# New beat tables for the fill of attention, the result's high parts one beat later and the norm's shift two beats sooner

## The edit

The tables for the first, the steady and the last sequences place some quarters in other beats; the order of the units is the same. The first line of each pair below is one (group, key tile). `HIGH_AT` moves ScalarE's copy of the finished result of a group (`attn_high`) from beat 12 to beat 13 of the next group. `SHIFT_AT` moves the small ScalarE operation `shift_of`, which waits for GpSimd's `scaled_mean`, from beat 54 to beat 52 of a sequence. No instruction is added or removed.

```diff
 FILL = {
-    (0, 0): ("Q3a", "Q3b", "Q3c", "Q3d T0"),
+    (0, 0): ("Q3ab", "", "Q3c", "Q3d T0"),
     (0, 1): ("", "", "VT", ""),
     (0, 2): ("T1", "T2", "", ""),
     (0, 3): ("", "T3", "Ka", ""),
-    (1, 0): ("Kb", "", "Kc", "Kd O0abc"),
-    (1, 1): ("O0d", "", "O1a", "O1b"),
-    (1, 2): ("", "O1c", "O1d Q0ab", "Q0c"),
-    (1, 3): ("Q0d", "", "O2a", ""),
+    (1, 0): ("Kbc", "", "Kd O0a", "O0bcd"),
+    (1, 1): ("", "", "O1a", ""),
+    (1, 2): ("O1b", "O1c", "O1d Q0a", ""),
+    (1, 3): ("Q0bc", "Q0d", "", "O2a"),
     (2, 0): ("O2b", "O2c", "", "O2d"),
-    (2, 1): ("", "", "O3a", "O3b"),
-    (2, 2): ("O3c", "O3d Q1a", "", ""),
-    (2, 3): ("", "Q1b", "Q1c", "Q1d"),
-    (3, 0): ("", "Q2a", "Q2b", "Q2c"),
+    (2, 1): ("", "", "O3a", ""),
+    (2, 2): ("O3b", "O3c", "O3d", ""),
+    (2, 3): ("", "Q1a", "Q1bc", "Q1d"),
+    (3, 0): ("Q2a", "", "Q2b", "Q2c"),
     (3, 1): ("", "", "Q2d", "Va"),
 FIRST_FILL = {
-    (0, 0): ("", "VT Q3a", "", "Q3b"),
-    (0, 1): ("Q3cd", "", "", ""),
-    (0, 2): ("", "", "", ""),
+    (0, 0): ("", "VT Q3a", "", "Q3bc"),
+    (0, 1): ("", "", "", ""),
+    (0, 2): ("Q3d", "", "", ""),
     (0, 3): ("", "T0", "T1", ""),
     (1, 0): ("", "", "T2", "T3"),
-    (1, 1): ("", "", "Kab", "Kc"),
-    (1, 2): ("Kd", "Q0ab", "", ""),
-    (1, 3): ("", "Q0c", "", "Q0d"),
+    (1, 1): ("", "", "Kabc", ""),
+    (1, 2): ("Kd", "Q0a", "", ""),
+    (1, 3): ("Q0b", "Q0c", "", "Q0d"),
-    (2, 3): ("Q2b", "", "Q2c", "Q2d"),
+    (2, 3): ("", "Q2b", "Q2c", "Q2d"),
 LAST_FILL = {
-    (1, 2): ("O1a", "", "O1bc", ""),
+    (1, 2): ("O1a", "O1b", "O1c", ""),
-HIGH_AT = (3, 0)
+HIGH_AT = (3, 1)
-SHIFT_AT = 54
+SHIFT_AT = 52
```

## What the kernel has to compute

```python
cond = jax.nn.silu(c) @ wc.T + bc
sh1, sc1, g1, sh2, sc2, g2 = jnp.split(cond, 6, axis=-1)
h = _ln(x) * (1.0 + sc1) + sh1
q = (h @ wq.T).reshape(b, n, HKV, REP, HD); k = ...; v = ...
scores = jnp.einsum('bqgrh,bkgh->bgrqk', q, k) * (1.0 / np.sqrt(HD))
a = jax.nn.softmax(scores, axis=-1)
out = jnp.einsum('bgrqk,bkgh->bqgrh', a, v).reshape(b, n, d)
x = x + g1 * (out @ wo.T)
h = _ln(x) * (1.0 + sc2) + sh2
x = x + g2 * (gelu(h @ w1.T + b1) @ w2.T + b2)
```

## Baseline

| | |
|---|---|
| timed, median of 3 (lowest, highest) | 1415.4 us (1413.36, 1415.44) |
| the profiled execution's own time; its span | 1418.17 us; 1416.2 us |
| TensorE matmul busy over the span | 1381.6 us (98%) |
| VectorE, ScalarE, GpSimd busy | 62%, 54%, 45% |
| TensorE busy, 100 to 650 us | 49.0 to 50.0 us in each 50 us |
| waits of TensorE between 60 and 740 us: `row_bank` for VectorE's `neg_max` | 2.9 us in 6 waits |
| the same: `key_bank` for ScalarE's `probs` | 2.8 us in 7 waits |
| TensorE's granted clock over the whole run | 0.997 of full speed |

### Its profile

The page is one execution under the profiler, slowest core; times in us unless marked ns, Lnnn a source line. Parts: engine busy times, 40 slices in busy tenths (PEclk is TensorE's granted clock), DMA queues, the critical chain, the costliest instruction groups (busy, mean ns, idle before and its releaser), DMA issues.

```text
span 1416.2 us, 19196 instructions
## 1 busy us (share of the span) xinstructions
PE 1381.6 (98%) x6681; PEld 991.2 (70%) x6681; DVE 881.1 (62%) x1481; ACT 763.5 (54%) x1375; POOL 641.7 (45%) x279
## 2 busy tenths in 40 slices
PE   6999999999999999999999999899999999999998
PEld 4655565665656566565567878788888888888886
DVE  3687787686777768677665565755475355733243
ACT  6377758576675856667756556534443344422221
POOL 3067687685867768587810085412032010311012
PEclk9999999999999999999999999999999999999999
DMA  8332222423233242323259685476662865546523
GB/s 285 88 90 59 67 92 82 123 78 106 57 91 96 83 117 80 110 57 87 78 165 266 137 277 152 156 253 193 179 193 66 303 189 164 155 156 195 149 82 119
DMA packets 163438, 193.85 MB, mean 137 GB/s; under 512 B 59960, under 2 KB 84552, under 8 KB 163344
## 3 DMA queue, kind: packets, MB, share of 16 engines
q1 hardware_dynamic: 163344, 192.64, 45.3%
HBM read 108.91 MB, written 40.93 MB: 106 GB/s over the span
## 4 chain that ended last, share of the span: by engine, by line
PE 82%; DVE 6%; SPq 3%; DMA 3%; ACT 2%; POOL 2%; issue 1%; DVEq 0%; ACTq 0%; POOLq 0%
PE acc L2388 18%; PE proj_bank L1183 13%; PE turn L2375 9%; PE key_bank L1267 8%; PE pv_bank L1276 7%; PE row_bank L1254 7%; PE up L2375 7%; PE up L1645 4%; PE acc L2339 3%; DVE neg_max L994 2%; PE sum_bank L1286 2%; SPq L559 2%; DMA gate_now<-gate_scratch 1%; POOL probs_sum L689 1%; PE proj_bank L1193 1%
## 5 line engine op out<-in xcount | busy, mean ns | idle before, releaser
L994 DVE TENSOR_REDUCE neg_max<-row_bank 128x1 f32<-128x512 f32 x512 | 337.7, 684 | 139.1 <-PE row_bank L1254 135.2
L818 ACT ACTIVATE probs<-key_bank 128x512 f32<-128x512 f32 x512 | 299.7, 598 | 159.4 <-PE key_bank L1267 149.0
L689 POOL TENSOR_TENSOR probs_sum<-probs_sum,probs 128x2048 f32<-128x2048 f32 x62 | 285.6, 4607 | 14.1 <-ACT probs L818 7.3
L2388 PE MATMUL acc<-w_t,hidden 128*128 128x512 f32 x1152 | 269.4, 390 | 0.3 <-DVE hidden L2231 0.3
L2388 PEld LDWEIGHTS acc<-w_t,hidden 128*128 128x128 f32 x1152 | 215.8, 188 | 46.7 <-DVE hidden L2231 1.7
L1267 PE MATMUL key_bank<-q_stack,k_stack 128*128 128x512 f32 x512 | 217.4, 428 | 3.3 <-ACT probs L818 2.8
L1254 PE MATMUL row_bank<-k_stack,q_stack 96*128 96x512 f32 x512 | 203.3, 408 | 4.4 <-DVE neg_max L994 2.9
L689 POOL TENSOR_TENSOR probs_sum<-probs 128x2048 f32<-128x2048 f32 x31 | 142.6, 4600 | 81.7 <-ACT probs L818 81.7
L1839 POOL TENSOR_TENSOR y<-y,resid 128x512 f32<-128x512 f32 x30 | 41.4, 1416 | 264.9 <-DVE y L2152 264.9
L1267 PEld LDWEIGHTS key_bank<-q_stack,k_stack 128*128 128x128 f32 x512 | 96.1, 188 | 83.3 <-issue 46.9
L1254 PEld LDWEIGHTS row_bank<-k_stack,q_stack 96*128 96x128 f32 x512 | 96.3, 188 | 38.9 <-DVE neg_max L994 17.1
(11 more groups left out here) (219 smaller groups left out, 1890.1 us busy)
## 6 DMA issues: line engine op xcount, KB each, us to landing
ring<-w1s_scratch SPq DMA_DIRECT2D x168, 256.0 KB, 3.7
q_stack<-spare SPq DMA_DIRECT2D x384, 64.0 KB, 2.0
hid_scratch<-spare SPq DMA_DIRECT2D x36, 256.0 KB, 4.9
spare<-hid_scratch SPq DMA_DIRECT2D x36, 256.0 KB, 2.7
xa<-in_x_dram SPq DMA_DIRECT2D x8, 1024.0 KB, 10.0
resid<-in_x_dram SPq DMA_DIRECT2D x8, 1024.0 KB, 7.2
x_scratch<-resid SPq DMA_DIRECT2D x8, 1024.0 KB, 4.5
spare<-in_L_cond_w_dram SPq DMA_DIRECT2D x32, 256.0 KB, 3.3
```

What stands on the lines that cost most here:

```text
L689: nc.gpsimd.tensor_tensor(probs_sum[:, :, :], first_in[:, :, :], probs[kt][:, :, :], ALU.add).then_inc(added, 1)
L818: nc.scalar.activation(probs[kt][:, r, :], key_bank[r % 2][:, :], ACT.Exp).then_inc(exp_done, 1)
L994: nc.vector.tensor_reduce(out=neg_max[:, g % 2, i:i + 1], in_=row_bank[(g + i) % 2][:, :], op=ALU.max, axis=AX.X, negate=True).then_inc(ro ...
L2388: last = nc.tensor.matmul(acc[tt][:, :], hidden[n % 2][i][:, tt * P:tt * P + P], w_t[:, j, 2 + k, :], start=(own == 0 and m == 0), stop=(o ...
```

## On the chip

Run time went up by 0.80%.

| | before | after |
|---|---|---|
| timed, median (lowest to highest) | 1415.4 us (1413.36 to 1416.23, 6 runs) | 1425.9 us (1422.67 to 1430.89, 6 runs) |
| ratio to before, 95% interval | | 1.0080 [1.0057, 1.0103] |
| the profiled execution's own time; its span | 1418.17; 1416.2 us | 1422.67; 1420.6 us |

A forecast was written before the change was run, and what follows sets the result against it. The prediction took TensorE to bound attention, with VectorE bounding group 0 of the first sequence. It summed 0.9 + 0.4 + 0.6 = 1.9 us off 1415.4, so about 1413.5 us, between 1409.0 and 1418.5.

The forecast's parts named there:

- TensorE bounds attention: Steady sequences: TensorE is busy 49 to 50 us of every 50, so reordering matmuls wins only what is left of short stalls.
- 2 us of real stall: Group 0, beats 6 to 10: VectorE's maxima and low part of h stall TensorE; the tables don't touch those beats.
- merged quarters and empty beats: Six steady sequences: merged quarters hide late score tiles, empty beats uncover about as much; net 0.15 us each, 0.9 us.
- the refilling: New tables' filling of short stalls from late score tiles: 0.7 us within reach per steady sequence, 0.15 us net.
- Q3's later low part: First sequence, group 0, bound by VectorE: it now follows three maxima, worth at most 0.6 us, counted as 0.4 us.
- The shift waits for GpSimd at beat 52: Holds beat 53's exp back under 1.5 us, where ScalarE idled 1.24 us anyway; no cost.
- 0.6 us of gain: Earlier shift leaves 0.2 us less work ahead of the norms, counted as 0.1 us a sequence.
- the later high parts: ScalarE's copy of a group's finished result, moved to beat 13 of the next group: claimed to cost nothing.
- The strongest way to slower: Row tiles waiting at empty beats 7, plus the held exp, give about 1421 us; chance of slower 0.14.
- empty beats that uncover waits: Beat 7 of groups 1 and 2: a row tile waits 0.5 us in two groups of each of six sequences.
- the held exp: Beat 53's exp, held back by the shift waiting for GpSimd; in the slower case it adds as much as the empty beats.

## Review

### Why the prediction was wrong

The forecast was 1413.5 us, 1.9 us less than before, from filling short stalls and moving work off ScalarE's path; the kernel took 1425.9 us against 1415.4 us, slower by 0.80% [0.57%, 1.03%], outside the range of 1409.0 to 1418.5 us.

**The main cause is a wait that the forecast left out.** A sequence is worked through in 64 beats. The new table ends O0, the first output projection tile of the sequence before, at beat 19 instead of beat 20. Its gate on VectorE follows two beats behind, at beat 21 instead of 22. The gate reads `gate_now`, which a DMA brings in each sequence, and SyncE issues that DMA only after the twelve that stack Q3, at the same time as before. In the kernel before, the DMA landed just as the gate came: 1.8 us of waits in three of six steady sequences. In the kernel after, all six gates waited, 2.8 to 4.0 us each, 20.6 us in all. VectorE works in order, so the row maxima behind the gate waited too, and TensorE's waits for them rose from 2.9 to 11.4 us. Moving that quarter of O0 alone in the kernel before made it slower by 0.57% [0.36%, 0.78%]; putting it back alone in the changed kernel gave 1413.8 us, 0.18% faster than the kernel before on the same chip (1416.6 us); and issuing the DMA ahead of the twelve, with the whole change in place, gave 1410.1 us, 0.46% faster than that. The parts do not quite add up: 0.57% less 0.18% is 0.39%, and the whole change cost 0.80%. A part of the rest may be TensorE's clock, which fell to half after two of the waits; that was not tested.

The steps of the forecast, one by one:

- *TensorE bounds attention, so only what reaches it counts.* Right. Of 18.8 us more of DMA waits on VectorE, 8.5 us reached TensorE; the rest passed under the value products and sums, in which no row tile is made, and under two row tiles whose banks were free. But the forecast's size for what holds TensorE there was off: it put 2 us of real stall in each sequence on the maxima at beats 6 to 10 of group 0. TensorE's own timeline has no gap above 0.12 us there; its instructions start late by about 1 us in all, an estimate from their starts. This term stood outside the sum.
- *The table moves only matmuls among each other; merged quarters and empty beats give 0.9 us net in the steady sequences.* This is the step that failed. It counted the beats of the matmuls, and of their takers only the row maxima and the exps. It did not ask what the moved gate needs besides its matmul. The rows to see it by were in the trace before: three gates waited 0.20, 0.51 and 1.08 us for the DMA, one waited 0.09 us, and for the other two it had landed only 0.4 us ahead of the gate. A gate that comes 2.7 us of TensorE's work earlier will then wait.
- *Apart from that, the refilling is a small gain.* Right in direction, and mis-sized. With O0's quarter put back, all else of the change was worth 0.18% [0.06%, 0.30%], 2.6 us where 1.9 us was forecast. With the DMA out of the way the tables were worth some 0.4% by the ratio of two runs (0.9954 with the new tables, 0.9993 with the old, the sooner DMA in both), more than the forecast's 1.9 us. By the traces of these two kernels it is 4.1 us in the six steady sequences, 0.7 us in each where 0.15 us was forecast. O0's last quarter at beat 19 has a share in it, once the DMA is early: with this quarter at beat 20 and the DMA late the kernel took 1413.8 us, and not 1410.1 us, and the sooner DMA by itself is worth only 0.07% [-0.02%, 0.17%]. Which other cells give the rest was not taken apart.
- *The first sequence gains 0.4 us from Q3's later low part.* Too large: with the sooner DMA in both kernels the first sequence takes 74.24 us with the old tables and 74.08 us with the new, and the other five traces agree (74.18 to 74.22 us old, 74.09 and 74.16 us new). It is about 0.1 us.
- *The shift waits for GpSimd at beat 52, but where ScalarE was idle anyway; no cost, and 0.6 us of gain.* The wait came (6.7 us in seven sequences) and cost nothing, but the gain did not show: with the two numbers alone, the shift at beat 52 and the copy of the high parts one beat later, the ratio was 1.0005 [0.9995, 1.0016]. So the later high parts cost nothing that can be measured either.
- *The strongest way to slower: empty beats that uncover waits, and the held exp, 1421 us.* Wrong cause, and a wrong sum: 0.5 us in two groups of six sequences is 6 us, and as much again for the exp would make about 1427 us. That this lies near the measured 1425.9 us is chance. With the empty beats and the held exp left in, and only O0's quarter back, the kernel was faster than before. The waits that appeared do stand at an empty beat, beat 7 of group 1, but it is the gate ahead of them that makes them: with one quarter moved in the kernel before, where this beat is not empty, they stand at the same row tile, 1.1 to 1.6 us each.

The Trainium skill, page "Perfetto Trace Analysis", section "DMA Instruction — HWDGE (DVE, Sync)", warns that the data movement of such a DMA lies outside the window that the profiler reports, so a DMA that looks fast may still be under way. The traces here agree: in the kernel after, the DMA of `gate_now` has a row of 0.58 us on SyncE's queue and lands 4.6 to 5.7 us after its issue.

### What to carry to other kernels

When a table moves a producer, its takers move as well: list every operand of each moved taker, loads too, and compare the landing of the last one with the new time of asking. A wait of a few tenths of a microsecond that shows in some repeats of a loop is a sign that there is next to no slack in the others (at most 0.4 us here), and a step that comes sooner can turn it into a full wait in all of them. Before giving up such a step, look whether the load can be issued sooner; here one DMA issued ahead of twelve others turned a loss of 0.8% into a gain of 0.5%, and without the new tables the same move gave nothing that could be told from noise.

### What the runs showed of the hardware

**A wait of two microseconds can cost more than itself.** The profiled execution after shows the granted clock of TensorE at half, the 1.2 GHz level, right after two of the six waits. Busy time in stretches of 2 us (count of instructions in brackets; behind the five engines the granted clock, the DMA share and GB/s):

```profile
510.00:512.00 2.00, 1.31 (x6) 0.75 (x4) 0.38 (x1) 1.15 (x2) 0.00 (x0) 1.00 0.75 233
512.00:514.00 2.00, 1.03 (x3) 0.73 (x4) 2.00 (x4) 0.17 (x1) 0.00 (x0) 0.91 1.04 403
514.00:516.00 2.00, 2.00 (x6) 1.52 (x6) 0.89 (x2) 0.91 (x2) 1.31 (x2) 0.50 1.05 409
516.00:518.00 2.00, 2.00 (x8) 1.55 (x7) 1.46 (x3) 1.37 (x3) 2.00 (x1) 0.73 0.42 113
518.00:520.00 2.00, 2.00 (x12) 1.11 (x14) 1.11 (x3) 1.12 (x3) 2.00 (x1) 1.00 0.00 0
```

The chain of waits of the same kernel shows what it does to a matmul:

```profile
514.30 1.28 PE proj_bank L1183 x3
...
515.59 0.43 PE key_bank L1267
```

Three projection matmuls take 1.28 us there instead of 0.70 us, and a score tile 0.43 us instead of 0.23 us. TensorE had stood still for 1.65 us ahead of this fall and for 2.24 us ahead of the other; waits of 1.09, 1.44, 1.68 and 2.03 us in the same trace were followed by none, so the length of the wait alone does not tell. Over the 20 us from 508 us and the 20 us from 592 us the mean granted clock was 0.91, which makes 1.8 us of full-speed work lost in each, an estimate. It fits the lengths of the steady sequences: 83.9 us on average in the four without a fall, 85.55 and 85.95 us in the two with one. In the kernel with one quarter moved, VectorE had six waits of 2.9 to 3.3 us for the DMA and TensorE six of 1.1 to 1.6 us behind them, and the profiled execution shows no such fall: 1.00 in all of the six stretches. So the fall does not follow every wait. It may be why the kernels with the waits also spread more (1422.67 to 1430.89 us and 1421.7 to 1429.6 us, against 1413.4 to 1416.2 us in the six runs of the kernel before): after the change, the three executions of 1427.5 us and more had a mean granted clock of 0.994, the three faster ones 0.996 or 0.997; with one quarter moved, the two of 1427.6 us and more had 0.995 and 0.996, the four faster ones 0.997 to 1.000. That link is read from these few numbers and was not tested.

The Trainium skill, page "TensorE: Matmul & The Clock Gate", Part 1, lists two states of the clock, 1.2 GHz and 2.4 GHz. The trace agrees with it: the whole stretch from 514 to 516 us reads 0.50, and matmuls there take about twice their time.

**The same small DMA landed sooner in another place of the queue.** The same 256 KB of `gate_now` landed 3.2 to 3.5 us after its issue where it went ahead of the twelve small DMAs, and 4.6 to 5.7 us after it (the kernel after) where it came behind the twelve and the 1 MB loads of `resid` and `xa` were issued right behind it. Whether what stands ahead of it or what stands behind it makes the difference was not tested. The twelve themselves take 7.5 to 8.7 us of SyncE's time to issue, so going ahead of them brought the landing forward by more than the 1 to 2 us by which the time from issue to landing became shorter.
